# Attention scores from one product with Wq Wk^T, and next-group transposes moved forward in the linear stage

## What was changed

The weights W_q and W_k are multiplied into one 256 x 256 matrix at the start. Each group then has one projection for the scores (two chunks of 128 instead of four) and its transposed normalised rows, kept in f32 by ScalarE (`keep_rows`), take the place of q. What the biases add to a score is a column c inside that projection and a 257th column of v, which the masks now add to the scores; v has 258 columns and one bank per tile instead of half a bank. VectorE takes v ahead of the wait for GpSimd's roots, the power. In the linear stage the transposes of the next group stand ahead of the last k and v product, and ScalarE takes q and the high parts ahead of the last positive k.

```diff
-                sp.dma_start(w_sb[:, :, :], w_qkv.rearrange("(c p) n -> p c n", p=P)).then_inc(s_w, 16)
+                sp.dma_start(wv_sb[:, :, 0:D], w_qkv[:, 2 * D:3 * D].rearrange("(c p) n -> p c n", p=P)).then_inc(s_wv, 16)
...
-                act.dma_start(bqk[:, :], bqkv_cols[:, 0:2 * KC]).then_inc(s_b, 16)
-                act.dma_start(bv_sb[:, :], b_qkv[2 * D:3 * D].partition_broadcast(P)).then_inc(s_b, 16)
+                act.dma_start(bqk[:, :], bqkv_cols[:, 0:2 * KC]).then_inc(s_bqk, 16)
+                act.dma_start(wqk_t[:, :, :], w_qk_t.rearrange("(c p) n -> p c n", p=P)).then_inc(s_w, 16)
+                act.dma_start(bv_sb[:, 0:D], b_qkv[2 * D:3 * D].partition_broadcast(P)).then_inc(s_b, 16)
...
-                def take_q_k(g):
+                def take_k(g):
 
                     if g >= 2:
                         act.wait_ge(s_s, GT * (g - 1))
-                    for m in range(2 * KC):
-                        act.wait_ge(s_qk, 2 * KC * g + m + 1)
-                        to = q_t[:, g % 2, m, :] if m < KC else k_t[:, g % 3, m - KC, :]
-                        act.activation(to, bank[2 + m % 2][:, :], ACT.Identity, bias=bqk[:, m:m + 1]).then_inc(s_qks, 1)
+                    for m in range(KC):
+                        act.wait_ge(s_qk, KC * g + m + 1)
+                        act.activation(k_t[:, g % 3, m, :], bank[2 + m][:, :], ACT.Identity, bias=c_sb[:, m:m + 1]).then_inc(s_qks, 1)
+
+                def keep_rows(g):
+
+                    if g >= 3:
+                        act.wait_ge(s_s, GT * (g - 2))
+                    for k in range(KC):
+                        act.wait_ge(s_xlo, KC * g + k + 1)
+                        act.activation(xn_t[:, g % 3, k, :], bank[2 + k][:, :], ACT.Copy).then_inc(s_xt32, 1)
...
-                act.wait_ge(s_w, 16)
-                act.activation(w_hi[:, :, 0:2 * D], w_sb[:, :, 0:2 * D], ACT.Copy).then_inc(s_whi, 1)
-                act.activation(w_hi[:, :, 2 * D:3 * D], w_sb[:, :, 2 * D:3 * D], ACT.Copy).then_inc(s_whi, 1)
+                act.wait_ge(s_alg, 1)
+                act.activation(wa_hi[:, :, :], bank[0][:, :].rearrange("p (c n) -> p c n", c=KC), ACT.Copy).then_inc(s_whi, 1)
                 copy_rows(0)
-                act.wait_ge(s_b, 16 * 6)
+                keep_rows(0)
+                act.wait_ge(s_wv, 16)
+                act.wait_ge(s_ext, 6)
+                act.activation(wv_hi[:, :, :], wv_sb[:, :, :], ACT.Copy).then_inc(s_whi, 1)
+                act.wait_ge(s_b, 16 * 5)
                 for g in range(G):
-                    take_q_k(g)
+                    take_k(g)
...
                         copy_rows(g + 1)
                     round_weights(g, 0)
+                    if g < G - 1:
+                        keep_rows(g + 1)
                     if g >= 1:
                         take_out(g - 1, 0)
...
-                    for h in range(2):
-                        dve.wait_ge(s_v, 2 * g + h + 1)
-                        dve.tensor_tensor(v_sb[:, g % 3, 2 * h:2 * h + 2, :], bank[4 + h][:, :].rearrange("p (t n) -> p t n", t=2),
-                                          bv_sb[:, :].unsqueeze(1).to_broadcast([P, 2, D]), ALU.add).then_inc(s_vs, 1)
+                    for t in range(GT):
+                        dve.wait_ge(s_v, GT * g + t + 1)
+                        dve.tensor_tensor(v_sb[:, g % 3, t, :], bank[4 + t % 2][:, 0:VE], bv_sb[:, :], ALU.add).then_inc(s_vs, 1)
...
                 def masked(g, t):
 
                     dve.wait_ge(s_s, GT * g + t + 1)
-                    if t:
-                        at = CONST_COLS["mask_own"][0]
-                        dve.tensor_tensor(sc[:, t % 2, 0:P + SPAN], bank[t % 2][:, 0:P + SPAN],
-                                          cst[:, at:at + P + SPAN], ALU.mult).then_inc(s_ss, 2)
-                        return
-                    dve.tensor_tensor(sc[:, t % 2, 0:P], bank[t % 2][:, 0:P], const("mask_own"),
-                                      ALU.mult).then_inc(s_ss, 1)
-                    at = CONST_COLS["mask_first"][0] + g * SPAN
-                    dve.tensor_tensor(sc[:, t % 2, P:P + SPAN], bank[t % 2][:, P:P + SPAN],
-                                      cst[:, at:at + SPAN], ALU.mult).then_inc(s_ss, 1)
+                    if t == 0:
+                        dve.wait_ge(s_vs, GT * (g + 1))
+                    at = CONST_COLS["mask_prev"][0] if t else CONST_COLS["mask_first"][0] + g * SPAN
+                    pb, tb = (g % 3, t - 1) if t else ((g - 1) % 3, GT - 1)
+                    dve.scalar_tensor_tensor(sc[:, t % 2, 0:P], bank[t % 2][:, 0:P], v_sb[:, g % 3, t, D:D + 1], const("mask_own"),
+                                             ALU.add, ALU.mult).then_inc(s_ss, 1)
+                    dve.scalar_tensor_tensor(sc[:, t % 2, P:P + SPAN], bank[t % 2][:, P:P + SPAN], v_sb[:, pb, tb, D:D + 1],
+                                             cst[:, at:at + SPAN], ALU.add, ALU.mult).then_inc(s_ss, 1)
...
-                dve.tensor_tensor(w_lo[:, :, 0:2 * D], w_sb[:, :, 0:2 * D], w_hi[:, :, 0:2 * D].bitcast(F32), ALU.subtract).then_inc(s_wlo, 1)
+                dve.tensor_tensor(wa_lo[:, :, :], bank[0][:, :].rearrange("p (c n) -> p c n", c=KC), wa_hi[:, :, :].bitcast(F32), ALU.subtract).then_inc(s_wlo, 1)
                 left(0)
+                dve.wait_ge(s_alg, 2)
+                dve.tensor_copy(c_sb[:, :], bank[1][:, 0:KC]).then_inc(s_ext, 1)
+                for k in range(KC):
+                    dve.tensor_copy(wv_sb[:, k, D:D + 1], bank[1][:, KC + k:KC + k + 1]).then_inc(s_ext, 1)
+                dve.tensor_copy(bv_sb[:, D:D + 1], bank[1][:, 2 * KC:2 * KC + 1]).then_inc(s_ext, 1)
                 dve.wait_ge(s_whi, 2)
-                dve.tensor_tensor(w_lo[:, :, 2 * D:3 * D], w_sb[:, :, 2 * D:3 * D], w_hi[:, :, 2 * D:3 * D].bitcast(F32), ALU.subtract).then_inc(s_wlo, 1)
+                dve.tensor_tensor(wv_lo[:, :, :], wv_sb[:, :, :], wv_hi[:, :, :].bitcast(F32), ALU.subtract).then_inc(s_wlo, 1)
...
                     if g + 1 < G:
                         dve.wait_ge(s_rsq, g + 2)
                         front(g + 1)
+                    take_v(g)
                     if g >= 2:
                         dve.wait_ge(s_rsq, g + 3)
                         out_rows(g - 2)
                     if g >= 3:
                         shift_of_residual()
-                    take_v(g)
                     if g >= 1:
...
                         pe.wait_ge(s_tx, KC * (g - 3))
-                    for m in range(2 * KC):
-                        if m >= 2:
-                            pe.wait_ge(s_qks, 2 * KC * g + m - 1)
+                    pe.wait_ge(s_xt32, KC * (g + 1))
+                    for m in range(KC):
                         cols = slice(m * P, (m + 1) * P)
-                        multiply(pe, bank[2 + m % 2][:, :], lambda k: w_hi[:, k, cols], lambda k: w_lo[:, k, cols],
+                        multiply(pe, bank[2 + m][:, :], lambda k: wa_hi[:, k, cols], lambda k: wa_lo[:, k, cols],
                                  lambda k: xn_hi[:, k, :], lambda k: xn_lo[:, k, :], KC, nothing, s_qk)
                     if g == 0:
                         pe.wait_ge(s_wlo, 2)
-                    for h in range(2):
-                        if g >= 1:
-                            pe.wait_ge(s_vs, 2 * g + h - 1)
-                        for t in (2 * h, 2 * h + 1):
-                            rows_t = slice(t * P, (t + 1) * P)
-                            multiply(pe, bank[4 + h][:, (t % 2) * D:(t % 2 + 1) * D],
-                                     lambda k: xn_hi[:, k, rows_t], lambda k: xn_lo[:, k, rows_t],
-                                     lambda k: w_hi[:, k, 2 * D:3 * D], lambda k: w_lo[:, k, 2 * D:3 * D], KC, nothing,
-                                     s_v if t % 2 else None)
+                    for t in range(GT):
+                        if GT * g + t >= 2:
+                            pe.wait_ge(s_vs, GT * g + t - 1)
+                        rows_t = slice(t * P, (t + 1) * P)
+                        multiply(pe, bank[4 + t % 2][:, 0:VE], lambda k: xn_hi[:, k, rows_t], lambda k: xn_lo[:, k, rows_t],
+                                 lambda k: wv_hi[:, k, :], lambda k: wv_lo[:, k, :], KC, nothing, s_v)
...
                         pe.matmul(bank[t % 2][:, 0:P], k_t[:, g % 3, k, t * P:(t + 1) * P],
-                                  q_t[:, g % 2, k, t * P:(t + 1) * P], start=(k == 0), stop=(k == KC - 1))
+                                  xn_t[:, g % 3, k, t * P:(t + 1) * P], start=(k == 0), stop=(k == KC - 1))
                     pb, tb = before(g, t)
                     for k in range(KC):
                         mm = pe.matmul(bank[t % 2][:, P:P + SPAN], k_t[:, pb, k, tb * P:(tb + 1) * P],
-                                       q_t[:, g % 2, k, t * P:t * P + SPAN], start=(k == 0), stop=(k == KC - 1))
+                                       xn_t[:, g % 3, k, t * P:t * P + SPAN], start=(k == 0), stop=(k == KC - 1))
...
```

(108 more changed lines are left out.)

## The computation

```python
# layer 1 (banded attention, span 64), on the normalised x
qkv = x @ W_qkv + b_qkv
q, k, v = jnp.split(qkv, 3, axis=-1)
scores = jnp.einsum('bid,bjd->bij', q, k) / np.sqrt(C * ATTN_SPAN)
scores = scores * _band_mask(T, ATTN_SPAN, x.dtype)[None, :, :]
out = _layer_norm(jnp.einsum('bij,bjd->bid', scores, v), ln_w, ln_b)
# layer 3 (linear attention, 16 heads), on the normalised x
qf = jax.nn.relu(x @ W_q.T + b_q) * dec
kf = jax.nn.relu(x @ W_k.T + b_k) * dec
v = x @ W_v.T + b_v
KV = jnp.einsum('bhnd,bhne->bhde', kf, v)
# layers 2 and 4: top-2 mixture of 8 experts (256 -> 512 -> 256, gelu)
x = x + layer(_layernorm(x))   # for each of the four layers
```

## The kernel as it stood

| | us |
|---|---|
| median of 3 runs | 974.65 |
| lowest and highest run | 970.54, 976.27 |
| profiled execution, its own time | 973.79 |
| span in the trace | 972.0 |
| TensorE matmul busy in the span | 853.8 (88%) |
| VectorE, ScalarE, GpSimd busy | 569.9, 438.3, 535.2 |

### Its profile

The page is one execution under the profiler, slowest core; times in us unless marked ns, Lnnn a source line. Parts: engine busy times, 40 slices in busy tenths (PEclk is TensorE's granted clock), DMA queues, the critical chain, the costliest instruction groups (busy, mean ns, idle before and its releaser), DMA issues. The chain is left out here.

```text
span 972.0 us, 19902 instructions
## 1 busy us (share of the span) xinstructions
PE 853.8 (88%) x5560; PEld 764.9 (79%) x5560; DVE 569.9 (59%) x1452; ACT 438.3 (45%) x877; POOL 535.2 (55%) x370
## 2 busy tenths in 40 slices
PE   5999998559999999999179998996399999999992
PEld 4899997449999998999157778995389999999992
DVE  6676656765555555555166655775755555555551
ACT  2455553325555555555023331544245555555551
POOL 3488674125787777786222230110257787777863
PEclk9999999559999999999679999996699999999996
DMA  9655456763444444454440005334734454444442
GB/s 304 240 174 173 152 189 235 269 213 62 72 79 78 78 77 79 75 80 61 88 145 23 1 1 195 131 110 156 255 62 77 75 83 78 78 73 71 79 69 32
DMA packets 80770, 111.11 MB, mean 114 GB/s; under 512 B 15200, under 2 KB 67040, under 8 KB 80160
## 3 DMA queue, kind: packets, MB, share of 16 engines
q0 software_dynamic: 27264, 37.82, 24.3%
q1 hardware_dynamic: 42528, 69.93, 20.7%
q10 hardware_dynamic: 10880, 2.11, 1.3%
HBM read 62.62 MB, written 47.22 MB: 113 GB/s over the span
## 5 line engine op out<-in xcount | busy, mean ns | idle before, releaser
L1146 POOL DMA_INDIRECT m_xg<-row_table,m_idx x142 | 159.8, 1126 | 88.3 <-issue 37.2
L1254 DVE TENSOR_TENSOR m_ht_lo<-m_ht,m_ht_hi 128x512 fp32r<-128x512 f32 x142 | 98.4, 693 | 146.8 <-ACT m_ht L1204 146.8
L1203 ACT ACTIVATE m_ht_hi<-bank 128x512 fp32r<-128x512 f32 x142 | 85.1, 599 | 209.6 <-PE bank L1305 209.6
L1153 POOL DMA_INDIRECT out_x<-m_y_sc,m_idx x71 | 115.7, 1630 | 43.6 <-SPq L1176 23.8
L1153 POOL DMA_INDIRECT sum<-m_y_sc,m_idx x71 | 114.0, 1606 | 42.1 <-SPq L1176 21.2
L280 PE MATMUL bank<-w_hi,m_xt_hi 128*128 x284 | 102.7, 443 | 1.1 <-ACT m_xt_hi L1190 1.1
L280 PE MATMUL bank<-w_hi,m_ht_hi 128*128 x568 | 102.0, 302 | 1.5 <-ACT m_ht_hi L1203 1.5
L1238 DVE TENSOR_TENSOR m_h<-bank,m_b 128x512 f32<-128x512 f32 x142 | 97.1, 684 | 5.9 <-PE bank L285 5.8
L1248 DVE TENSOR_TENSOR m_y<-bank,m_b 128x256 f32<-128x256 f32 x142 | 60.3, 425 | 59.3 <-PE bank L285 57.7
L285 PE MATMUL bank<-w_hi,m_ht_lo 128*128 x568 | 90.5, 281 | 0.0
L285 PE MATMUL bank<-w_hi,m_xt_lo 128*128 x284 | 90.2, 399 | 0.0
(11 more groups left out here) (218 smaller groups left out, 1633.2 us busy)
## 6 DMA issues: line engine op xcount, KB each, us to landing
a_stage<-in_w SPq DMA_DIRECT2D x16, 512.0 KB, 4.2
w_low<-a_stage SPq DMA_DIRECT2D x16, 512.0 KB, 2.9
m_w_lo<-w_low SPq DMA_DIRECT2D x4, 2048.0 KB, 10.2
w_lo<-w_low SPq DMA_DIRECT2D x2, 2560.0 KB, 10.1
a_x_sb<-in_x SPq DMA_DIRECT2D x8, 512.0 KB, 9.5
sum<-a_x_sb SPq DMA_DIRECT2D x8, 512.0 KB, 2.9
row_table<-a_rows_sb SPq DMA_DIRECT2D x8, 512.0 KB, 3.8
m_b<-in_b SPq DMA_DIRECT2D x2, 2048.0 KB, 7.4
```

Of the source, the lines that this page charges most:

```text
L1146: pool.indirect_dma_start(xg[s % RING][:, :], None, table, bass.IndirectOffsetOnAxis(idx[:, s:s + 1], 0)).then_inc(s_g[s % RING], 16)
L1153: pool.indirect_dma_start(total, bass.IndirectOffsetOnAxis(idx[:, s:s + 1], 0), y_sc[s % RING][:, :], None, compute_op=ALU.add).then_inc(s ...
L1203: act.activation(ht_hi[:, :, :], in_bank, ACT.Gelu).then_inc(f_ghi, 1)
L1254: dve.tensor_tensor(ht_lo[:, :, :], ht[:, :, :], ht_hi[:, :, :].bitcast(F32), ALU.subtract).then_inc(f_glo, 1)
```

## On the chip

Change in run time: -0.42%.

| | before | after |
|---|---|---|
| median of 20 runs each, us | 974.67 | 969.06 |
| lowest and highest, us | 967.88, 977.86 | 962.32, 972.93 |
| span in the trace, us | 972.0 | 968.9 |
| first projection of the attention stage starts, us | 13.86 | 15.15 |
| its seven later groups start, us | 27.63, 45.38, 61.62, 80.63, 99.55, 118.47, 137.39 | 29.24, 44.31, 59.46, 82.51, 101.08, 121.31, 139.72 |

The ratio is 0.9958, 95% interval 0.9939 to 0.9976. The kernel is 0.4% faster, where 15 us (1.5%) were forecast. The attention stage, from which 11 us were expected, gave nothing: its last group starts 2.3 us later than before. The mixtures, whose code is untouched, differ too: from its first gather to its last scatter GpSimd's queue takes 260.95 us before and 263.80 after in the first, 263.60 and 258.73 in the second.

What follows compares the result with a forecast made beforehand. The prediction took TensorE to set the pace in the attention stage and waits for ScalarE's high parts to delay linear groups. About 11 us there plus 4 us in the linear stage made 15 us, so 959.5 us, range 950 to 969.

Steps and rivals of the forecast that it cites:

- The attention stage, from which 11 us were expected: Attention stage: 15 us saved over seven steps, less start delays of 3 and 1.5 us, leaves about 11 us.
- TensorE sets the pace, and half of the q and k products go: Attention stage: TensorE's 18.92 us step has no gap; halving the 5.56 us q and k products saves 2.78 us a step.
- New waits of 0.6 us a step, so 2.2 us net in seven steps: Attention stage: waits for v's bank and the kept rows cost about 0.6 us a step, leaving 2.2 net, 15 us altogether.
- its slower case: Attention stage: VectorE-GpSimd loop exceeds 18.92 us or opens gaps lowering the granted clock; 980 us, chance of slower 0.05.
- The start, 3 us and another 1.5: Attention start: weight product, rounding and bias products delay the first projection, 3 us net, and 1.5 us around the second group.
- The linear stage, 4 us: Linear stage: moving transposes and high parts forward removes each group's 0.62 us wait for ScalarE, 4 us for seven groups.
- The strongest contrary case, the loop of moments, power and residual through GpSimd: Attention stage: this loop, with taking v inside it, exceeds 18.92 us or opens gaps; 980 us, chance of slower 0.05.
- The sum: Whole kernel: about 11 us from attention plus 4 us from linear, 15 us saved, giving 959.5 us, range 950 to 969.

## Review

### Why the prediction was wrong

**The main cause.** Taking v ahead of the power (GpSimd's reciprocal roots) closed a loop through three engines that is nearly as long as the step it should have shortened. VectorE now writes the shift, which ScalarE needs to normalise an earlier group's rows, only after TensorE's last v product of the step. ScalarE's normalised rows, high parts, weight rounding and kept rows (the transposed rows that stand in for q) follow in line behind that shift, and TensorE waits for the kept rows before it can go on to the next step's products. The steady step was 18.92 us before and 18.57 after. With only the shift put ahead of the last two tiles of v, the steps were 16.79 and 17.10 us and the kernel took 963.52 us, a ratio of 0.9896 to the kernel before, where the change itself has 0.9958. The loop is not the whole loss: with it gone, the last group of the attention stage starts 4.8 us earlier than before, and some 11 us were forecast. Most of the rest is the fourth step, 4.0 us longer than before with the change and still 2.5 us longer with the shift ahead. Together they took the gain back: with the attention part alone the ratio was 0.9999 (0.9975 to 1.0023).

**TensorE sets the pace, and half of the q and k products go.** Right for the kernel before, and the term of 2.78 us a step was right: the products that took 5.56 us take 2.83 (82.51 to 85.34).

**New waits of 0.6 us a step, so 2.2 us net in seven steps.** This is the step that failed. The forecast looked at each engine's busy time and named the kept rows and the v bank (the place in PSUM where TensorE leaves v) as waits, but did not follow the kept rows back along the program order of ScalarE and VectorE. The wait for the kept rows alone was 1.68 to 1.85 us in each of four steps, 7.1 us, and the waits for v's bank 7.3 us. A steady step kept 0.35 us of the 2.2. The trace of the kernel before already held what was needed: ScalarE got the shift at 87.5 us, ahead of v, and took the high parts as soon as the transposes were done.

**The early steps.** In the fourth step, 23.05 us against 19.01 before, TensorE waited 3.35 us for VectorE to free v's bank. VectorE was late because a small addition to the variances, 0.17 us when undisturbed, took 2.01 us while GpSimd subtracted weights. Delays of that kind were there before (1.68 and 1.85 us) without a wait of TensorE for v: v then had half a bank for each of the four tiles, while with one bank a tile the third product waits for the first to be taken. With GpSimd's subtraction cut to 8 columns the addition took 0.17 us, the wait fell to 1.49 us and the step to 19.96 us. That is still 0.9 us more than before, and the granted clock rose with it, from 0.93 to 1.00 in the window from 50 to 75 us, so the addition's share of the 3.1 us is not separated from the clock's.

**The clock.** A gap can cost more than its length: in the sixth step the transposes took 1.78 us in place of about 1.05 after a wait of 1.78 us,

```profile
114.44 1.78 PE L216 MATMUL bank<-cst,a_rows_sb 128*128 128x128 f32 x8 [1.78 <-ACT xn_t L413]
```

and that step lasted 20.23 us against 18.57 and 18.41 on its two sides, 1.7 us more. The granted clock was 0.93 in the windows from 50 to 75 and from 100 to 125 us, where it was 1.00 before (1.00 is the upper level, 2.4 GHz; less is a mean with the lower, 1.2 GHz). The prediction put such losses only into its slower case. The same wait of 1.78 us one step earlier left the transposes at 1.06 us, and in the traces of the attention part alone and of the kernel with the bias addition held back, which share this code, the sixth step has its wait, a clock of 1.00 and a length of 18.58 and 18.57 us. So the wait by itself does not decide it, and 1.7 of the 2.3 us by which the last group is later belong to this one execution; what decides stays open.

**The start, 3 us and another 1.5.** Too large: the first projection began 1.29 us later, the second group 1.61 us later, and the third already 1.07 us earlier than before.

**The linear stage, 4 us.** The linear part alone measured 0.9959 (0.9939 to 0.9979) of the kernel before, 4.0 us by the middle of the interval. That the size came out was luck, as the way did not hold. The waits for ScalarE's high parts fell from 7.1 to 2.4 us over the stage (five of the eight groups had waited 0.62 us, the second 2.31), but VectorE's row writes, moved forward, now fall on GpSimd's bias addition and take 3.38 instead of 1.41 us, so that TensorE waits for rows, 0.60 us in a steady group and 4.3 us over the stage. A steady group takes 11.69 us against 11.75. In the trace the stage is 2.1 us shorter, and the first two groups alone, 23.7 us against 26.6, give more than that: the second group waits 1.18 us in place of 2.31, and the granted clock from 502 to 516 us is 1.00 where it was 0.88. With the bias addition held back behind the row writes, these took 1.38 us, a group 10.88 us, and the kernel 963.85 us (ratio 0.9898).

**The strongest contrary case, the loop of moments, power and residual through GpSimd.** Not what happened: with 4.7 us of GpSimd's work a step taken away, the steady step stayed at 18.58 us. The loop that bound ran beside it, over the shift and ScalarE. The 980 us named for that case do not follow from its words: 2 us lost in each of eight steps on top of the forecast of 959.5 give 975.5 us, and 980 only if the start's 4.5 us, already in the forecast, are counted twice.

**The sum.** 15 us were forecast and 5.6 came; 969.06 us lies just above the range of 950 to 969, since the range allowed for a part of the attention gain being lost and not for all of it. No term stood for the mixtures. From its first gather to its last scatter GpSimd's queue in the first one took 263.7 to 264.5 us in the five traces with the new attention stage and 260.8 and 261.0 us in the two with the old, some 3 us more with the same code there; no run tells whether the change causes this, or how.

### What to carry to other kernels

When work is taken from the pacing engine, follow each new dependency back through the program order of every engine on its way, and add up the loop from one step to the next: an engine that is busy for half of its time can still bound the step by where its instructions stand. Moving one instruction earlier on an engine moves everything behind it later, so ask who waits for what was pushed back. An operation brought forward may land on another engine's work that slows it; its duration at the old place is no estimate for the new one.

### What the runs showed of the hardware

A write of VectorE from SBUF to SBUF with scalars per partition was not done until a GpSimd operation begun just before it had ended. A cut of the timeline after at 527 us shows the first of the four row writes by itself:

```profile
524.68 2.39 POOL L1507 TENSOR_TENSOR b_x_sb<-b_x_sb,b_bias_o 128x1024 f32<-128x1024 f32 x1
...
524.82 2.41 DVE L1537 TENSOR_SCALAR b_rows_sb<-b_x_sb,b_mean_var,b_rsqrt 128x256 f32<-128x256 f32 x1 [0.45 <-POOL b_rsqrt L1498]
```

It takes 2.41 us and ends at 527.23, 0.16 us after GpSimd's 527.07, and all four take 3.38 us; undisturbed the four take 1.38. VectorE's evictions of k and v from PSUM kept their 0.41 to 0.42 us beside GpSimd's bias addition in the run that held it back. The Trainium skill, "SBUF — State Buffer", section "Who interferes with whom", states that a VectorE instruction in a 2-port mode and a GpSimd instruction share one pair of ports, that "Whoever issues first gets the shared pair for the whole instruction", and that the other is blocked. The trace agrees in that the write, begun 0.14 us after GpSimd's addition, is held to its end and not merely slowed; no row shows in which mode it ran.
